# An LSTM step in two halves: o's sums and the whole h move from VectorE to GpSimd

## What was changed

The sums of o's two columns, for both halves, go from VectorE to GpSimd (`sum_of_o`), as does the whole h (`whole_h`). Their tiles, o's sum and tanh c, are in SBUF now, since GpSimd reads and writes them. The sigmoid of o signals nothing any more: who needs it waits for tanh c, which ScalarE makes after it. high_h and whole_h of a half signal the same semaphore (hl_a, hl_b), and low_h waits until it has counted both. VectorE's order per step becomes: transposes A, sum A, transpose B, multiply A, sum B, new_c A, transpose of o B, multiply B, high_h A, new_c B, low_h A, high_h B, low_h B. GpSimd's instructions on x are spread over the four steps, one behind each step's four new ones. The diff, without the two lists of semaphores, the second half's line on ScalarE, VectorE's `whole_h` and the last wait for xadd, which moves to GpSimd too:

```diff
@@ class Half
-                self.pre_gif, self.pre_o = pre[:, 0:3 * M], pre[:, 3 * M:4 * M]
+                self.pre_gif, self.pre_o = pre[:, 0:3 * M], sbt("PREO" + name, [P, M])[:]
...
-                self.tanh_c = pst("TC" + name)[:, 0:M]
+                self.tanh_c = sbt("TC" + name, [P, M])[:]
@@ GpSimd
+            def sum_of_o(half, u):
+                lo, hi = half.o
+                at = 2 * B * u
+                return nc.gpsimd.tensor_tensor(by_unit(half.pre_o), GT[:, lo:hi, at:at + B], GT[:, lo:hi, at + B:at + 2 * B], ALU.add)
+
+            def whole_h(half, v, u):
+                return nc.gpsimd.tensor_tensor(HH[:, v, u, half.cols], half.sig_o[:], half.tanh_c, ALU.mult)
...
-                    done = pool.snap(r * 2 + (v + 1))
-                    pool.wait_ge(s["xw"], done)
-                    pool.wait_ge(s["xh"], pool.snap(r * 2 + (v + 2)))
-                    parts_of_x(xt_ahead[:, :, bass.ds(r * UB + v * VB, VB)], v, pool.snap(r * 2 + (v + 3)))
-                    ready = pool.snap(r * U + (v * V + V + 1))
-                    pool.wait_ge(s["h_a"], ready)
-                    pool.wait_ge(s["h_b"], ready)
-                    here = xt[:, :, bass.ds(r * UB + v * VB, VB)].rearrange("p c (u b) -> p c u b", b=B)
-                    nc.gpsimd.tensor_tensor(here, here, HH[:, v].rearrange("p u (c b) -> p c u b", b=B), ALU.add).then_inc(s["xadd"], 1)
+                    hi, lo = parts(XH[:, v])[:, :, :, 0, :], parts(XH[:, v])[:, :, :, 1, :]
+                    for u in range(V):
+                        now = pool.snap(r * U + (v * V + u + 1))
+                        pool.wait_ge(s["to_a"], now)
+                        sum_of_o(first, u).then_inc(s["preo_a"], 1)
+                        pool.wait_ge(s["to_b"], now)
+                        sum_of_o(second, u).then_inc(s["preo_b"], 1)
+                        if u == 0:
+                            pool.wait_ge(s["xadd"], pool.snap(r * 2 + (v + 1)))
+                        pool.wait_ge(s["tc_a"], now)
+                        whole_h(first, v, u).then_inc(s["hl_a"], 1)
+                        pool.wait_ge(s["tc_b"], now)
+                        whole_h(second, v, u).then_inc(s["hl_b"], 1)
+                        ahead = xt_ahead[:, :, bass.ds(r * UB + v * VB, VB)]
+                        if u == 0:
+                            pool.wait_ge(s["xw"], pool.snap(r * 2 + (v + 1)))
+                            pool.wait_ge(s["xh"], pool.snap(r * 2 + (v + 2)))
+                            nc.gpsimd.tensor_tensor(XC[:], ahead, SXB[:], ALU.mult).then_inc(s["xscaled"], 1)
+                        if u == 1:
+                            nc.gpsimd.tensor_tensor(hi, by_step(ahead), by_step(SXB[:]), ALU.mult).then_inc(s["xhi"], 1)
+                        if u == 2:
+                            made = pool.snap(r * 2 + (v + 3))
+                            pool.wait_ge(s["xscaled"], made)
+                            pool.wait_ge(s["xhi"], made)
+                            nc.gpsimd.tensor_tensor(lo, by_step(XC[:]), hi, ALU.subtract).then_inc(s["xh"], 1)
+                        if u == V - 1:
+                            pool.wait_ge(s["hl_b"], pool.snap(r * (2 * U) + 2 * (v * V + u + 1)))
+                            here = xt[:, :, bass.ds(r * UB + v * VB, VB)].rearrange("p c (u b) -> p c u b", b=B)
+                            nc.gpsimd.tensor_tensor(here, here, HH[:, v].rearrange("p u (c b) -> p c u b", b=B), ALU.add).then_inc(s["xadd"], 1)
@@ ScalarE, both halves
-                        nc.scalar.activation(first.sig_o[:], first.pre_o, ACT.Sigmoid, scale=scale).then_inc(s["o_a"], 1)
+                        nc.scalar.activation(first.sig_o[:], first.pre_o, ACT.Sigmoid, scale=scale)
@@ VectorE, one step
-                        if u == 0:
-                            dve.wait_ge(s["xadd"], dve.snap(r * 2 + (v + 1)))
+                        twice = dve.snap(r * (2 * U) + 2 * (v * V + u + 1))
                         dve.wait_ge(s["gates_a"], now)
...
                         dve.wait_ge(s["g_a"], now)
                         multiply(first).then_inc(s["pr_a"], 1)
-                        dve.wait_ge(s["to_a"], now)
-                        both_parts(first.pre_o, u, first.o).then_inc(s["preo_a"], 1)
+                        dve.wait_ge(s["tr_b"], now)
+                        both_parts(second.pre_gif, u, second.gif).then_inc(s["pre_b"], 1)
                         dve.wait_ge(s["pr_a"], now)
                         new_c(first).then_inc(s["c_a"], 1)
-                        dve.wait_ge(s["tr_b"], now)
-                        both_parts(second.pre_gif, u, second.gif).then_inc(s["pre_b"], 1)
                         transposed(second, v, second.o).then_inc(s["to_b"], 1)
-                        dve.wait_ge(s["o_a"], now)
-                        dve.wait_ge(s["tc_a"], now)
-                        high_h(first, u).then_inc(s["hi_a"], 1)
-                        whole_h(first, v, u).then_inc(s["hi_a"], 1)
                         dve.wait_ge(s["g_b"], now)
                         multiply(second).then_inc(s["pr_b"], 1)
-                        dve.wait_ge(s["to_b"], now)
-                        both_parts(second.pre_o, u, second.o).then_inc(s["preo_b"], 1)
-                        dve.wait_ge(s["hi_a"], dve.snap(r * (2 * U) + (2 * (v * V + u) + 2)))
-                        low_h(first, v, u).then_inc(s["h_a"], 1)
+                        dve.wait_ge(s["tc_a"], now)
+                        high_h(first, u).then_inc(s["hl_a"], 1)
                         dve.wait_ge(s["pr_b"], now)
                         new_c(second).then_inc(s["c_b"], 1)
-                        dve.wait_ge(s["o_b"], now)
+                        dve.wait_ge(s["hl_a"], twice)
+                        low_h(first, v, u).then_inc(s["h_a"], 1)
                         dve.wait_ge(s["tc_b"], now)
-                        whole_h(second, v, u).then_inc(s["hi_b"], 1)
-                        high_h(second, u).then_inc(s["hi_b"], 1)
-                        dve.wait_ge(s["hi_b"], dve.snap(r * (2 * U) + (2 * (v * V + u) + 2)))
+                        high_h(second, u).then_inc(s["hl_b"], 1)
+                        dve.wait_ge(s["hl_b"], twice)
                         low_h(second, v, u).then_inc(s["h_b"], 1)
```

More of the change, by code:

```diff
@@ L260, in lstm @@
         s = Sems(nc, ctx, tag, "bias biasd biasp exponent usual sxb xh xscaled xhi xw sq vmax root prep zero br0 ones amaxk amax amaxall cond dbl hi lo next "
-                               "gates_a tr_a to_a pre_a preo_a g_a o_a pr_a c_a tc_a hi_a h_a "
-                               "gates_b tr_b to_b pre_b preo_b g_b o_b pr_b c_b tc_b hi_b h_b xadd "
+                               "gates_a tr_a to_a pre_a preo_a g_a pr_a c_a tc_a hl_a h_a "
+                               "gates_b tr_b to_b pre_b preo_b g_b pr_b c_b tc_b hl_b h_b xadd "
                                + " ".join(f"wh{k}" for k in range(wh_there, NC)))
@@ L373, in _ @@
                 parts_of_x(xt[:, :, n * VB:(n + 1) * VB], n, n + 1)
+            def sum_of_o(half, u):
[4 more added lines that the diff above has]
+                return nc.gpsimd.tensor_tensor(HH[:, v, u, half.cols], half.sig_o[:], half.tanh_c, ALU.mult)
+            by_step = lambda a: a.rearrange("p c (u b) -> p c u b", b=B)
@@ L386, in _ @@
+            pool.wait_ge(s["xadd"], 2 * ROUNDS + 2)
         @block.tensor
@@ L501, in steps @@
                         act.wait_ge(s["preo_b"], now)
-                        nc.scalar.activation(second.sig_o[:], second.pre_o, ACT.Sigmoid, scale=scale).then_inc(s["o_b"], 1)
+                        nc.scalar.activation(second.sig_o[:], second.pre_o, ACT.Sigmoid, scale=scale)
                         act.wait_ge(s["c_b"], now)
@@ L608, in next_h @@
                 return H[:, (u + 1) % V, half.chunks, at:at + 2 * B]
-            def whole_h(half, v, u):
-                return nc.vector.tensor_tensor(HH[:, v, u, half.cols], half.sig_o[:], half.tanh_c, ALU.mult)
             def high_h(half, u):
@@ L636, in _ @@
                         multiply(first).then_inc(s["pr_a"], 1)
-                        dve.wait_ge(s["to_a"], now)
-                        both_parts(first.pre_o, u, first.o).then_inc(s["preo_a"], 1)
+                        dve.wait_ge(s["tr_b"], now)
+                        both_parts(second.pre_gif, u, second.gif).then_inc(s["pre_b"], 1)
                         dve.wait_ge(s["pr_a"], now)
                         new_c(first).then_inc(s["c_a"], 1)
-                        dve.wait_ge(s["tr_b"], now)
-                        both_parts(second.pre_gif, u, second.gif).then_inc(s["pre_b"], 1)
                         transposed(second, v, second.o).then_inc(s["to_b"], 1)
-                        dve.wait_ge(s["o_a"], now)
-                        dve.wait_ge(s["tc_a"], now)
-                        high_h(first, u).then_inc(s["hi_a"], 1)
-                        whole_h(first, v, u).then_inc(s["hi_a"], 1)
                         dve.wait_ge(s["g_b"], now)
```

(15 more changed lines are left out.)

## The program it belongs to

```python
def step(carry, xw_t):                       # 1,024 times, one after the other
    prev_h, prev_c = carry                   # (4, 512) each
    a = xw_t + prev_h @ Wh                   # (4, 2048); xw = x @ Wx + b
    i, f, o = sigmoid(a[:, :512]), sigmoid(a[:, 512:1024]), sigmoid(a[:, 1024:1536])
    g = tanh(a[:, 1536:])
    next_c = f * prev_c + i * g
    next_h = o * tanh(next_c)
    return (next_h, next_c), next_h
```

## Baseline

| | before |
|---|---|
| median of 3 runs | 8,198.3 us (8,195.3 to 8,200.6) |
| the profiled execution | 8,200.2 us |
| its span in the profile | 8,197.8 us |
| granted TensorE clock, mean over the span | 0.977 of full speed |
| TensorE, VectorE, ScalarE, GpSimd busy | 67%, 69%, 28%, 10% of the span |

### Profiler output for the unedited kernel

The page is one execution under the profiler, slowest core; times in us unless marked ns, Lnnn a source line. Parts: engine busy times, 40 slices in busy tenths (PEclk is TensorE's granted clock), DMA queues, the critical chain, the costliest instruction groups (busy, mean ns, idle before and its releaser), DMA issues. The chain is left out here.

```text
span 8197.8 us, 410594 instructions
## 1 busy us (share of the span) xinstructions
PE 5499.8 (67%) x169280; PEld 4151.5 (51%) x169280; DVE 5649.4 (69%) x37427; ACT 2290.9 (28%) x12741; POOL 845.8 (10%) x2143
## 2 busy tenths in 40 slices
PE   0666666666666666666883666666666666666666
PEld 0455555555555555555431555555555555555555
DVE  7666666666666666666677666666666666666666
ACT  5322222222222222222354222222222222222222
POOL 5100000000000000000012000000000000000000
PEclk5999999999999999999996999999999999999999
DMA  2000000000000000000001000000000000000001
GB/s 82 16 0 0 0 0 0 0 0 0 0 0 0 0 0 0 0 0 0 0 0 42 0 0 0 0 0 0 0 0 0 0 0 0 0 0 0 0 0 41
DMA packets 32261, 37.24 MB, mean 5 GB/s; under 512 B 6112, under 2 KB 22496, under 8 KB 32224
## 3 DMA queue, kind: packets, MB, share of 16 engines
q1 hardware_dynamic: 32224, 36.76, 1.3%
HBM read 28.34 MB, written 8.39 MB: 4 GB/s over the span
## 5 line engine op out<-in xcount | busy, mean ns | idle before, releaser
L404 PE MATMUL q_PA<-scratch,q_H 128*8 128x256 f16 (+1 forms) x32768 | 1260.9, 274 | 1148.3 <-DVE q_H L619 1148.3
L404 PE MATMUL p_PA<-scratch,p_H 128*8 128x256 f16 (+1 forms) x32768 | 1260.6, 274 | 1145.4 <-DVE p_H L619 1145.3
L404 PEld LDWEIGHTS q_PA<-scratch,q_H 128*8 128x8 f16 (+1 forms) x32768 | 647.1, 90 | 1640.1 <-DVE q_H L619 1613.1
L404 PEld LDWEIGHTS p_PA<-scratch,p_H 128*8 128x8 f16 (+1 forms) x32768 | 647.1, 90 | 1637.6 <-DVE p_H L619 1610.8
L404 PE MATMUL q_PB<-scratch,q_H 128*8 128x256 f16 (+1 forms) x32768 | 1249.7, 273 | 0.0
L404 PE MATMUL p_PB<-scratch,p_H 128*8 128x256 f16 (+1 forms) x32768 | 1249.6, 273 | 0.0
L593 DVE STREAM_TRANSPOSE q_GT<-q_PA 128x192 f32<-128x192 f32 (+1 forms) x2048 | 526.3, 295 | 743.8 <-PE q_PA L404 743.8
L593 DVE STREAM_TRANSPOSE p_GT<-p_PA 128x192 f32<-128x192 f32 (+1 forms) x2048 | 526.3, 295 | 743.3 <-PE p_PA L404 743.3
L404 PEld LDWEIGHTS q_PB<-scratch,q_H 128*8 128x8 f16 (+1 forms) x32768 | 833.8, 92 | 60.8
L404 PEld LDWEIGHTS p_PB<-scratch,p_H 128*8 128x8 f16 (+1 forms) x32768 | 833.9, 92 | 60.4
L492 ACT ACTIVATE q_GBA<-q_PREA 128x24 f32<-128x24 f32 x1024 | 196.0, 191 | 1968.9 <-DVE q_PREA L598 1968.9
(11 more groups left out here) (220 smaller groups left out, 9761.2 us busy)
## 6 DMA issues: line engine op xcount, KB each, us to landing
scratch<-in_x_dram SPq DMA_DIRECT2D x8, 1024.0 KB, 5.3
out_dram<-xa SPq DMA_DIRECT2D x16, 512.0 KB, 5.9
xb<-in_L_cond_Wx_dram SPq DMA_DIRECT2D x8, 384.0 KB, 6.5
xb<-in_L_cond_Wh_dram SPq DMA_DIRECT2D x8, 384.0 KB, 6.3
xa<-in_L_cond_Wx_dram SPq DMA_DIRECT2D x8, 384.0 KB, 6.0
xa<-in_L_cond_Wh_dram SPq DMA_DIRECT2D x8, 384.0 KB, 5.9
xb<-in_L_cond_Wx_dram SPq DMA_DIRECT2D x8, 128.0 KB, 6.8
xb<-in_L_cond_Wh_dram SPq DMA_DIRECT2D x8, 128.0 KB, 6.6
```

What stands on the lines that cost most here:

```text
L404: last = nc.tensor.matmul(half.banks[buf][Q * j:Q * j + rows, 0:GA * Q], H[:, u, k, 0:rows], w16[:, part, k, j, half_cols(half)], start=False,
```

## On the chip

Change in run time: -1.1%.

After: 8,111.1 us median (8,110.2 to 8,113.0, 4 runs), before 8,198.4; the ratio is 0.9894, interval 0.9877 to 0.9911. That is 87 us less, under half of the 184 forecast. Measured from its first transposes to its last, the first loop is 41 us shorter and the second 44, nearly all of it: the mean step went from (8,198 - 816) / 2,048 = 3.60 us to 3.56.

The account below looks back on a forecast made before the run. A chain of waits, no full engine, bounds the kernel. Low_h B's gain of 0.16 less 0.07 for the hold nets 0.09 us over 2,048 steps, 184 us: 8,198 to 8,014; range a little under 7,870 to 8,240.

Parts of the forecast that it names:

- step 6: First half: TensorE starts at 6.77 instead of 6.69; its 28 products take 0.58 to 0.60, ready at about 7.36.
- TensorE's wait for the first half growing instead of that for the second: A listed sign of the forecast being wrong: TensorE waiting longer for the first half of h, not the second.
- the rival that would bring it about: GpSimd's small instructions take 0.24 to start, 0.32 to run, delaying low_h A: 370 us slower, 8,570; chance 14%.
- Steps 1 to 3: VectorE: nothing changes up to new_c A; multiply B gains 0.11; new_c B at 6.41 instead of 6.56, 0.15 so far.
- Step 4: Second half, VectorE: high_h B starts behind one wait at 6.81 and is no longer the last.
- Step 5: GpSimd's whole_h B, last input of low_h B: start 0.09, run 0.23, hand-over 0.04; low_h B 0.16 us earlier.
- The hold: GpSimd's instruction on x makes low_h B 0.09 late in three steps of four, giving back 0.07 us per step.
- L227's row: Trace row: VectorE's one-element-wide L227 took 1.72 us because it began inside GpSimd's L134; both ended at 35.55.
- SBUF's price: ScalarE's tanh c into SBUF costs nothing extra: gates of B into SBUF and tanh c into PSUM both read 0.18 us.
- the rival with L467's row: ScalarE takes longer into SBUF: tanh c takes 0.20, as L467 does, leaving 0.07 a step: 8,055; chance 8%.

Follow-up runs that it names:

- the later x alone: The changed kernel with GpSimd's instruction on x made to wait until low_h B has run, by a one-element instruction in its place: 8,109.4 us.
- one part: The kernel before with only the semaphores for the sigmoid of o removed, so high_h A and whole_h B wait once, for tanh c: 7,916.1 us.

## Looking back

### Why the prediction was wrong

- **What failed is step 6**, the cover for the first half. "28 take 0.58 to 0.60" was scaled up from the row of 16 weight loads; the matmuls take 0.77, and even the 28 loads 0.65. With 0.77, step 6's own low_h A gives 6.77 + 0.77 = 7.54 against 7.52 before: no gain. Its low_h A was put 0.04 too late (1.95 for 1.91), with GpSimd's whole_h A as the last input; it is high_h A. The sign "TensorE's wait for the first half growing instead of that for the second" named the right place, but the rival that would bring it about had a slow GpSimd as its cause.
- **Steps 1 to 3 held.** Multiply B comes 0.03 behind the gates of B, new_c B stands 1.81 behind the transposes (1.95 before), and low_h B starts 2.53 instead of 2.70: 0.17, forecast 0.16. It bought a little, since the first half had only 0.06 to give.
- **Step 4 was under-valued.** I counted the single wait of high_h B as no longer last. The waits were the dearest part of the kernel before; but the change's order puts high_h A behind multiply B, and there they are worth nothing.
- **Step 5 held.** Start 0.08 behind the release, 0.20 us (forecast 0.09 and 0.23), hand-over 0.03.
- **The hold was right in size and wrong in effect.** Low_h B took 0.26 to 0.32 in three steps of four and 0.17 in the fourth, as said from L227's row; it agrees with the rule of the Trainium skill, "SBUF — State Buffer", Who interferes with whom, that I cited. It costs nothing here, since the second half is not last; the later x alone moved 8,111.1 to 8,109.4.
- **SBUF's price** was put at nothing, by a row with its input in PSUM; it is 0.028 for tanh c, from SBUF to SBUF, as the rival with L467's row had it. In the change it is hidden: high_h A starts behind multiply B, whole_h A behind sum B, and the second half is not last.
- **Where the 87 us are from.** Medians of the first loop, from the starts of the transposes: before, seven steps of eight take 3.58 to 3.59 us and the eighth, with the hold of the sum of A, 3.70; after, all take 3.56 to 3.57. The mean went from 3.602 to 3.562, which is 83 us if both loops are like the first (the second lost 2 more). The hold is 0.014 of the mean, 29 us. The rest, 0.026 or 54 us, fits the slack of 0.06, less the 0.03 by which low_h A comes later (1.91 for 1.88). That the spreading of x took the hold away was not tried by itself.

### What to carry to other kernels

Where two chains join, work out both to the join before pricing a change to one. The gain is capped by the other's slack, and that slack must be timed by matmul starts, not by weight loads. Ahead of any move to another engine, look for instructions behind two waits on the chain, and drop the one that the releasing engine's order already implies. Try the parts of a change one by one: here one part gave 281 us and the rest took 194 of them back.

### What the runs showed of the hardware that I had not expected

- A VectorE instruction behind two waits starts 0.10 us after the last of them, behind one wait 0.03, even when the other had been met well before (the sigmoid of o A ended 0.12 before tanh c A). The Trainium skill, "Perfetto Trace Analysis", Identifying Dependency Chains, says that an instruction with waits on several engines may get a separate semaphore instruction ahead of it. The trace agrees, with the EVENT_SEMAPHORE of L645 and L657, 2,048 each, and the 0.07 from its start to that of high_h A; here both waits are for one engine, ScalarE.
- GpSimd has it too: in the kernel with whole_h A ahead of sum B, whole_h A starts 0.14 us behind tanh c with two waits and 0.08 with one.
- ScalarE takes 0.208 us for 8 elements from SBUF to SBUF, 0.178 from PSUM to SBUF and 0.180 from SBUF to PSUM.
- GpSimd's sum of 8 elements takes 0.20 us, starts 0.08 behind its release and is followed by the next 0.16 later.
